# The query and key weight pieces of the expert attention move from one float32 product to three bf16 products

## The diff under test

The `qk` pieces leave the list `WHOLE`; their halves are made while the segment attention runs, rounded by ScalarE (two pieces behind the copy of its queries, two behind its copy of `pT`), remainders by GpSimd. The token halves (`xT_parts`) are made ahead of the gates. The `qk` products become split products; later pieces take up the pairs of halves as the `qk` products release them.

```diff
-WHOLE = [("qkv", i) for i in range(3)] + [("out", 0)] + [("qk", i) for i in range(4)] + [("wv", h) for h in range(AHEAD)] + [("w2", 0), ("w2", 1)]
+WHOLE = [("qkv", i) for i in range(3)] + [("out", 0)] + [("wv", h) for h in range(AHEAD)] + [("w2", 0), ("w2", 1)]
...
-        self.by = ["" if (kind, n) in WHOLE else "dve" if kind == "w2" or i % 2 == 0 or (kind, n) == ("w1", 3) else "pool"
+        self.by = ["" if (kind, n) in WHOLE else "pool" if kind == "qk" else "dve" if kind == "w2" or i % 2 == 0 or (kind, n) == ("w1", 3) else "pool"
...
         def _(pool):                                  # segment attention
             norm.root(pool)
             nc.gpsimd.memset(v[:], 0.0).then_inc(zeroed, 1)
+            stream.low(pool, "pool", 4)
...
             nc.scalar.copy(qT[:].rearrange("p g k -> p (g k)"), bank[1][:]).then_inc(*by_act.step("q"))
+            stream.high(act, 2, released)
...
             nc.scalar.copy(pT[:, 0:G, :].rearrange("p m q -> p (m q)"), bank[0][:]).then_inc(*by_act.step("pT0"))
+            stream.high(act, 4, released)
...
-        split_steps = [f"v{h}" for h in range(AHEAD, H)] + [f"y{h}" for h in range(H)]
+        split_steps = [f"qk{n}" for n in range(4)] + [f"v{h}" for h in range(AHEAD, H)] + [f"y{h}" for h in range(H)]
...
             product(nc, psY[:, 0:2 * P], chunks(xT), chunks(wsel)).then_inc(*by_pe.step("gates"))
+            pe.wait_ge(*by_dve.after("low"))
             for n in range(4):
-                product(nc, quad[:, n, :], chunks(xT), chunks(stream.whole(pe, "qk", n))).then_inc(*by_pe.step(f"qk{n}"))
+                w = stream.piece(pe, "qk", n)
+                split_product(nc, quad[:, n, :], *parts(xT_parts), *map(chunks, w)).then_inc(*by_pe.step(f"qk{n}"))
...
-            act.wait_ge(*by_pe.after("gates"))
-            nc.scalar.activation(gates[:].rearrange("p s h e -> p (s h e)"), psY[:, 0:2 * P], ACT.Exp, scale=-1.0).then_inc(*by_act.step("sigmoid"))
             act.wait_ge(*by_act.after("xT"))
             act.wait_ge(*by_dve.after("xT"))
             nc.scalar.copy(xT_parts[:, 0], xT[:]).then_inc(*by_act.step("high"))
+            act.wait_ge(*by_pe.after("gates"))
+            nc.scalar.activation(gates[:].rearrange("p s h e -> p (s h e)"), psY[:, 0:2 * P], ACT.Exp, scale=-1.0).then_inc(*by_act.step("sigmoid"))
             for n in (0, 2):
...
-                stream.high(act, 1 + n // 2, released)
+                stream.high(act, PAIRS + 1 + n // 2, released)
...
             nc.vector.tensor_copy(flat(xT[:, 2:4, :]), psV[0][:, 0:2 * P]).then_inc(*by_dve.step("xT"))
+            dve.wait_ge(*by_act.after("high"))
+            nc.vector.tensor_tensor(xT_parts[:, 1], xT[:], xT_parts[:, 0], ALU.subtract).then_inc(*by_dve.step("low"))
...
-            dve.wait_ge(*by_act.after("high"))
-            nc.vector.tensor_tensor(xT_parts[:, 1], xT[:], xT_parts[:, 0], ALU.subtract).then_inc(*by_dve.step("low"))
             dve.wait_ge(*by_dve.after("keep"))
```

More of the change, by code:

```diff
@@ L1066, in expert_attention @@
         by_pe = Steps(sem("by_pe"), pe_names)
-        by_act = Steps(sem("by_act"), "xT sigmoid high qk0 qk2 qkT0 qkT2 exp0 exp1 exp2 exp3 pT0 pT2".split() + [f"turn{h}" for h in range(H)])
-        dve_names = "norm xT sigmoid keep qk1 cos0 sin0 rotated0 qk3 cos1 sin1 rotated1 qkT1 qkT3 low weigh0 v0 max0 sub0 max1 sub1 max2 sub2 max3 sub3 weigh1 v1 " \
+        by_act = Steps(sem("by_act"), "xT high sigmoid qk0 qk2 qkT0 qkT2 exp0 exp1 exp2 exp3 pT0 pT2".split() + [f"turn{h}" for h in range(H)])
+        dve_names = "norm xT low sigmoid keep qk1 cos0 sin0 rotated0 qk3 cos1 sin1 rotated1 qkT1 qkT3 weigh0 v0 max0 sub0 max1 sub1 max2 sub2 max3 sub3 weigh1 v1 " \
                     "pT1 weigh2 v2 pT3 weigh3 v3 weigh4 v4 sum inv scaled weigh5 v5".split()
@@ L1142, in _ @@
             pe.wait_ge(*by_dve.after("pT3"))
-            pe.wait_ge(*by_dve.after("low"))
             for s in range(last):
```

## What the kernel has to compute

```python
x = x + cross_attention(ctx, layernorm(x), mask)
x = x + segment_attention(layernorm(x))          # softmax over every second key, 16 heads of 32
x = x + ffn_block(layernorm(x))

def _moe_attn(x, Wq, Wk, Wv, Wo, Wsel_v, Wsel_o):      # the first half of ffn_block
    q = _rope(jnp.einsum('bsd,hdp->bhsp', x, Wq))      # 16 heads of 64
    k = _rope(jnp.einsum('bsd,hdp->bhsp', x, Wk))
    gv = _gate(x, Wsel_v)                              # sigmoid, the best 2 of 8 experts kept
    v = jnp.einsum('bsd,bhse,hedp->bhsp', x, gv, Wv)
    att = jax.nn.softmax(jnp.einsum('bhsp,bhtp->bhst', q, k) / np.sqrt(P), axis=-1)
    o = jnp.einsum('bhst,bhtp->bhsp', att, v)
    go = _gate(x, Wsel_o)
    return jnp.einsum('bhsp,bhse,hepd->bsd', o, go, Wo)
```

## Baseline

| what | value |
|---|---|
| time, median of 2 runs | 386.56 us (386.25 to 386.87) |
| the profiled execution's own time | 387.09 us |
| its span on the slowest core | 385.3 us |
| spans of the 8 cores | 375.7 to 385.3 us |
| busy share: TensorE, weight load, VectorE, ScalarE, GpSimd | 88%, 60%, 73%, 49%, 25% |
| HBM read | 61.37 MB |

### Its profile

One profiled execution on the slowest core, in us unless ns is written; L12 is line 12 of the kernel. 1 busy time (PEld: TensorE's weight loads), 2 busy tenths in 40 slices (PEclk: granted clock), 3 DMA queues, 4 the chain that ended last, 5 costly groups with the idle time before them and its releaser, 6 DMA issues.

```text
span 385.3 us, 7333 instructions; the slowest of 8 cores (375.7 to 385.3 us)
## 1 busy us (share of the span) xinstructions
PE 339.0 (88%) x2952; PEld 229.4 (60%) x2952; DVE 281.8 (73%) x453; ACT 190.2 (49%) x277; POOL 95.8 (25%) x73
## 2 busy tenths in 40 slices
PE   5587699999999998777999799999797799997993
PEld 5237555985796686544967545545353355553983
DVE  0685378979988998895133295979999998666763
ACT  2474038767767766691111024513576467765600
POOL 5016200006000021100000003500754748866001
PEclk9599699999999999698899899999999999999998
DMA  6999402304320230940999999999999999700000
GB/s 144 306 222 268 100 0 64 91 17 133 92 74 3 64 97 9 275 164 3 286 321 336 329 278 189 349 342 337 332 335 343 277 315 328 298 0 2 2 0 29
DMA packets 16643, 68.89 MB, mean 179 GB/s; under 512 B 3916, under 2 KB 4300, under 8 KB 10210
## 3 DMA queue, kind: packets, MB, share of 16 engines
q1 hardware_dynamic: 15698, 67.94, 58.0%
q0 software_dynamic: 912, 0.48, 0.6%
HBM read 61.37 MB, written 0.26 MB: 160 GB/s over the span
## 4 chain that ended last, share of the span: by engine, by line
PE 24%; DVE 15%; DMA 7%; SPq 2%; issue 2%; POOL 2%; ACT 1%; DVEq 0%
DVE halves L196 8%; DMA sin<-in_rope_sin 7%; PE ma_quad L224 4%; PE ma_psV L224 3%; PE ma_psY L53 2%; PE ff_bank L224 2%; PE ma_psY L55 2%; PE ma_psY L54 2%; PE ma_quad L244 2%; DVE ma_weighted L1207 2%; SPq L172 1%; PE ff_bank L53 1%; PE ff_bank L54 1%; PE ff_bank L55 1%; DVE ma_gated L1272 1%
## 5 line engine op out<-in xcount | busy, mean ns | idle before, releaser
L196 POOL TENSOR_TENSOR halves<-raw,halves 128x2048 bf16<-128x2048 f32 x9 | 41.6, 4624 | 40.9 <-ACT halves L184 40.9
L736 ACT ACTIVATE xa_probs<-xa_psT 128x512 f32<-128x512 f32 x64 | 38.2, 599 | 26.6 <-PE xa_psT L635 25.7
L184 ACT CAST halves<-raw 128x2048 bf16<-128x2048 f32 x21 | 40.0, 1904 | 17.0 <-PE ma_psV L55 9.5
L784 DVE TENSOR_REDUCE xa_row_max<-xa_psS 128x1 f32<-128x512 f32 x64 | 42.8, 684 | 5.7 <-PE xa_psS L623 4.9
L53 PE MATMUL xa_psP<-halves,context 128*128 128x128 bf16 x256 | 46.0, 223 | 0.0
L54 PE MATMUL xa_psP<-halves,context 128*128 128x128 bf16 x256 | 45.9, 223 | 0.0
L55 PE MATMUL xa_psP<-halves,context 128*128 128x128 bf16 x256 | 45.9, 223 | 0.0
L798 DVE TENSOR_TENSOR xa_pT<-xa_probs,xa_pT 128x512 bf16<-128x512 f32 x60 | 42.3, 709 | 0.3
L196 DVE TENSOR_TENSOR halves<-raw,halves 128x2048 bf16<-128x2048 f32 x12 | 37.1, 3088 | 1.6 <-ACT halves L184 1.6
L738 ACT ACTIVATE xa_pT<-xa_psT 128x512 bf16<-128x512 f32 x60 | 35.7, 596 | 0.0
L623 PE MATMUL xa_psS<-xa_k_lanes,xa_q_lanes 97*128 97x512 bf16 x64 | 24.3, 390 | 8.6 <-DMA xa_q_lanes<-xa_q_lo 4.5
(11 more groups left out here) (235 smaller groups left out, 752.2 us busy)
## 6 DMA issues: line engine op xcount, KB each, us to landing
raw<-in_stream SPq DMA_DIRECT2D x32, 1024.0 KB, 11.3
context<-in_stream SPq DMA_DIRECT2D x16, 1024.0 KB, 11.2
xa_k_lanes<-xa_k_hi SPq DMA_DIRECT2D x64, 64.0 KB, 2.0
xa_k_lanes<-in_ctx SPq DMA_DIRECT2D x4, 512.0 KB, 9.7
xa_v_parts<-in_ctx SPq DMA_DIRECT2D x4, 512.0 KB, 11.8
xa_k_lanes<-xa_k_lo SPq DMA_DIRECT2D x32, 64.0 KB, 2.2
xa_wqo<-in_xattn_wq SPq DMA_DIRECT2D x1, 1024.0 KB, 17.1
xa_wqo<-in_xattn_wo SPq DMA_DIRECT2D x1, 1024.0 KB, 6.5
```

What stands on the lines that cost most here:

```text
L184: (self.nc.scalar.copy(hi, raw) if by == "act" else self.nc.gpsimd.tensor_scalar(hi, raw, 1.0, None, ALU.mult)).then_inc(self.high_done, 1)
L196: engine.tensor_tensor(lo, self.raw[i % self.slots], hi, ALU.subtract).then_inc(self.low_done[by], 1)
L736: ins = nc.scalar.activation(probs[:, k, :], src, ACT.Exp, scale=DH ** -0.5)
L784: nc.vector.tensor_reduce(row_max[:, a % 2, k:k + 1], src, AX.X, ALU.max).then_inc(s.sem_drained["S", "dve"], 1)
```

## Forecast, written ahead of the run

Bound by the chain from the sine table through TensorE's query and key products, then VectorE's splits in the head loop: 3.4 us saved less 0.8 us lost leaves about 2.6 us, giving 384.0 us (381.3 to 386.8 in 8 of 10 cases).

## Timing with the edit

The edit saved 0.9% of the run time.

The changed kernel took 385.23 us (median of 44 runs), the kernel before 388.77 us in the same comparisons (median of 42). The ratio is 0.991, with a 95% interval of 0.9889 to 0.9932: 3.5 us faster, between 2.6 and 4.3 us. The profiled execution took 384.17 us.

What follows compares the result with a forecast made beforehand.

Steps and rivals of the forecast that it cites:

- The four pieces hold TensorE and the path for 13.8 us: Query and key products behind the gates: 13.81 us becomes 10.4 us as 48 bf16 matmuls, 3.4 us less on the path.
- The added splits fit into the segment attention: Per piece 1.9 us of ScalarE and 4.1 us of GpSimd, hidden in roughly 31 us of segment attention.
- the feared other outcome: GpSimd's four splits end late, the root delays the gates by more than is gained: near 387.5 us; no separate chance given.
- The gates start with the sine table: Expert attention waits for the sine table's transfer, landing at 217.4 us; transposed tokens stood ready 1.4 us earlier.
- costs a net 0.8 us: First exponential behind the first output piece's cast comes only 0.4 us earlier; the other three catch up, net loss 0.8 us.
- The gain is carried through the head loop: About 2.6 us gained before the head loop survives it, since VectorE's splits and not the loads set the pace.

## Afterwards

### Why the prediction was right in direction and a little short in size

The forecast was 384.0 us, 2.6 us below the 386.56 us known then. The change measured 385.23 us against 388.77 us: 3.5 us, or 2.6 to 4.3 us. So the forecast gain lies at the lower end of the interval. That the time itself came within 1.2 us is in part luck: the two runs known before were 2.2 us below the later median of 42, and the gain that was too small by 1.0 us made up for some of that.

Times below are from the start of the gates, the products of the tokens with `wsel` that open this stretch. Each is given for cores whose gates ran mostly at the lower of TensorE's two clock levels and for cores where they ran at the full one. The first VectorE split is its first subtraction of the head loop, which leaves the remainder half of a weight piece.

- *The four pieces hold TensorE and the path for 13.8 us and will take 10.4 us as bf16 products, so that all behind them comes 3.4 us earlier.* Right, and this is the main cause of the result: the four pieces took 10.4 us (10.36 us to the value product at full clock, 48 matmuls of 0.216 us; the forecast's rounded 0.22 us would give 10.6 us), and the scores, the products of queries with keys, began 22.6 us after the gates instead of 25.9 us (20.9 instead of 24.2 us on cores with the gates at full clock). With the float32 products put back, and the loads of their buffers held behind them as before, all else of the change kept, they began at 25.9 and 24.2 us again and the kernel took 1.0018 of the time before (0.9981 to 1.0055). With only the loads held and the bf16 products kept the ratio was 0.9868 (0.9833 to 0.9902), so the products, and not the loads, carry the gain.
- *The added splits fit into the segment attention.* Right. From the first statistics of the segment attention to the transposed tokens of the expert attention it is 34.14 us with the change on the profiled core and was 34.17 us before. GpSimd's last added split ended 0.66 us before the root of the normalisation began on that engine, and GpSimd stood idle just before that root on all eight cores. So the feared other outcome, in which GpSimd's splits collide with VectorE, end late and delay the root and the gates behind it, did not come.
- *The gates start with the sine table.* True of the profiled core, but before the change only of four of the eight; on the other four the tokens were ready last. The saving was the same on both, 3.4 us.
- *ScalarE's wait for the load of the first output piece, whose cast stands ahead of the first exponential, costs a net 0.8 us.* That the load would come no earlier was right: this cast began 24.2 to 26.3 us after the gates before and 24.6 to 26.9 us with the change (22.9 to 28.3 us in a second trace). But the cost was mis-sized, because it was taken as a constant. It is a threshold. Where the first exponential came by about 28 us after the gates (lower clock) or 26.4 us (full clock), about 5.5 us behind the scores, the other three caught up and nothing was lost: the first VectorE split moved by 3.4 us, from 39.7 to 36.3 us. With ScalarE's cast moved behind the four exponentials they began at 25.2 us, and that split still stood at 36.3 us. Where the load came later, the loss was 0.2 to 0.5 us on three of the 16 cores of two traces, and 3.6 and 3.3 us on two, the slowest of their execution, there with the clock's fall behind the wait. The mean over the 16 cores is 0.5 us. Before the change the scores came 3.4 us later and the same load had that much more slack: with the old products put back, one core (full clock) had its first exponential at 29.8 us and its first split at 38.0 us, where it always was.
- *The gain is carried through the head loop, where VectorE's splits set the pace.* Right on average. From the first VectorE split to the last head the loop took 86.5, 88.5 or 90.6 us on every core before and after, and 84.5 us on two cores of a second trace of the change; the mean of the eight cores was 88.3 us before and 88.5 and 87.8 us with the change. Which of these lengths a core gets scatters by more than the gain and is no effect of the change that the traces show.

### What to carry to other kernels

A float32 product that lies on the path is worth splitting into bf16 when idle engines can make the halves before the path needs them; the saving is the difference of the matmul times (13.8 against 10.4 us here), up to the next list behind it. Look for that list first: here it was VectorE's, close behind, and taking another third of the products away gave nothing (0.993 of the time before, against 0.991 for the change). When a stretch gets shorter, the loads in it do not: a transfer that just sufficed becomes a wait, and in an engine's ordered list it holds up work that does not need it, so put the step that needs the late load behind the steps that don't. Here that left no core with a late first split, though the kernel's time could not be told apart from that of the change.

### What the runs showed of the hardware

VectorE's and GpSimd's splits, the subtractions that leave the remainder half of a weight piece, exclude each other in these traces. VectorE's split takes 2.28 us alone. On core 1 before the change, GpSimd's and VectorE's splits in the head loop, from the timeline:

```profile
284.72 4.07 POOL L196 TENSOR_TENSOR halves<-raw,halves 128x2048 bf16<-128x2048 f32 x1 [4.06 <-ACT halves L184]
...
298.93 4.08 POOL L196 TENSOR_TENSOR halves<-context,halves 128x2048 bf16<-128x2048 f32 x1 [4.06 <-ACT halves L184]
```

```profile
285.24 5.70 DVE L196 TENSOR_TENSOR halves<-raw,halves 128x2048 bf16<-128x2048 f32 x1
...
299.45 5.70 DVE L196 TENSOR_TENSOR halves<-context,halves 128x2048 bf16<-128x2048 f32 x1
```

VectorE starts 0.52 us behind GpSimd and ends 2.15 us after it: after GpSimd's end it needs nearly the 2.28 us that a split takes alone, so it stood still until then. On core 5 with the change, at the same place of the loop as the second pair:

```profile
298.54 2.28 DVE L196 TENSOR_TENSOR halves<-context,halves 128x2048 bf16<-128x2048 f32 x1
```

```profile
299.70 5.06 POOL L196 TENSOR_TENSOR halves<-context,halves 128x2048 bf16<-128x2048 f32 x1 [5.74 <-ACT halves L184]
```

Here VectorE is first, and GpSimd's split takes 1 us more. The Trainium skill, page "SBUF — State Buffer", section "SBUF: two separate sides", calls the pair of ports that these two share "an exclusive lock, not a bandwidth split", held for the whole instruction by whoever starts first. The traces agree, in both orders.

The loop falls into step with this lock. Of the first nine VectorE splits 3, 4, 6 or 7 took over 3.4 us, and the loop from the first of them to the last head took 84.5, 86.5, 88.5 or 90.6 us, on every core of all eight traces taken: the steps are about 2 us. On each core of the kernel before and of the change, the long splits ended with one spell of the lower TensorE clock. The windows of core 1 before show it (start:end, length, busy time of PE, PEld, DVE, ACT and POOL, granted clock, DMA share, GB/s):

```profile
287.85:291.85 4.00, 1.81 (x11) 0.99 (x9) 3.97 (x3) 2.61 (x2) 1.99 (x2) 1.00 1.00 369
291.85:295.85 4.00, 4.00 (x23) 2.05 (x21) 4.00 (x4) 1.54 (x2) 3.02 (x1) 1.00 0.95 281
...
302.00:306.00 4.00, 1.81 (x11) 0.96 (x10) 3.97 (x3) 2.67 (x2) 1.99 (x2) 1.00 0.97 283
306.00:310.00 4.00, 4.00 (x14) 1.91 (x13) 4.00 (x4) 0.00 (x0) 3.08 (x1) 0.57 0.98 270
```

From 302 us TensorE is busy for 1.81 of 4 us while VectorE is held in its long split, then its granted clock is 0.57, and after that VectorE's splits come ahead of GpSimd's. From 287.85 us it was busy for the same 1.81 of 4 us, and the clock stayed at 1.00, so this waiting alone does not say when the spell comes. The earlier the spell comes, the shorter is the loop, in these steps. That the slow spell itself breaks the step is only argued, from the order of events; no run forced it.
